# A new order of the work on five engines, and new homes in PSUM, in a one-layer vision transformer

**Profile.** One profiled execution on the slowest core, in us unless ns is written; L12 is line 12 of the kernel. 1 busy time (PEld: TensorE's weight loads), 2 busy tenths in 40 slices (PEclk: granted clock), 3 DMA queues, 4 the chain that ended last, 5 costly groups with the idle time before them and its releaser, 6 DMA issues.

```text
span 112.4 us, 3937 instructions
## 1 busy us (share of the span) xinstructions
PE 105.5 (94%) x1589; PEld 87.3 (78%) x1589; DVE 73.9 (66%) x173; ACT 66.0 (59%) x160; POOL 49.1 (44%) x87
## 2 busy tenths in 40 slices
PE   6997999999999999999999869999998999999990
PEld 4785899989898887787877647687786778888960
DVE  0002279992796989759796969987699386453532
ACT  0352342459165747968762749968866667859430
POOL 2067054900115447924596773347610348074310
PEclk9999999999999999999999999999999999999999
DMA  3999999110000010165504111943200011002122
GB/s 82 302 331 390 400 391 390 69 52 0 0 6 0 3 47 17 35 204 151 172 3 110 42 52 46 229 89 32 30 5 6 3 50 44 5 0 96 52 93 93
DMA packets 8634, 11.59 MB, mean 103 GB/s; under 512 B 1064, under 2 KB 6056, under 8 KB 8616
## 3 DMA queue, kind: packets, MB, share of 16 engines
q1 hardware_dynamic: 8616, 11.34, 31.3%
HBM read 8.98 MB, written 2.36 MB: 101 GB/s over the span
## 4 chain that ended last, share of the span: by engine, by line
PE 85%; DMA 5%; SPq 3%; issue 2%; DVE 1%; ACT 1%
PE psum L785 51%; PE psum L811 10%; PE psum L859 6%; DMA tok_bias<-b_tok 5%; PE psum L805 5%; PE psum L818 4%; PE psum L843 3%; SPq L356 2%; PE psum L903 2%; PE psum L833 2%; PE psum L880 1%; PE psum L917 1%; DVE h L635 1%; PE psum L891 1%; PE psum L929 0%
## 5 line engine op out<-in xcount | busy, mean ns | idle before, releaser
L551 POOL TENSOR_SCALAR var_eps<-moments 128x1 f32<-128x1 f32 x18 | 5.8, 321 | 35.2 <-DVE moments L609 35.1
L785 PE MATMUL psum<-w,y 128*128 128x256 f32 x72 | 18.8, 389 | 0.1
L785 PE MATMUL psum<-y,w 128*128 128x256 f32 (+1 forms) x80 | 17.5, 363 | 0.0
L785 PEld LDWEIGHTS psum<-y,w 128*128 128x128 f32 x80 | 13.8, 190 | 2.3 <-issue 0.6
L635 DVE TENSOR_TENSOR h<-psum,tok_bias 128x256 f32<-128x256 f32 x9 | 3.7, 423 | 16.4 <-DMA tok_bias<-b_tok 8.8
L785 PEld LDWEIGHTS psum<-w,y 128*128 128x128 f32 x72 | 12.6, 190 | 2.5 <-ACT y L507 0.7
L583 POOL TENSOR_TENSOR probs<-probs,row_inv 128x512 f32<-128x512 f32 x8 | 10.0, 1260 | 8.2 <-DVE row_inv L682 8.2
L811 PE MATMUL psum<-tok_parts,pix_parts 128*128 128x256 f32 x90 | 12.1, 289 | 0.0
L811 PEld LDWEIGHTS psum<-tok_parts,pix_parts 128*128 128x128 f32 x90 | 11.2, 191 | 0.1
L554 POOL TENSOR_TENSOR rstd<-var_eps,power 128x1 f32<-128x1 f32 x18 | 10.4, 578 | 1.5
L739 DVE SCALAR_TENSOR_TENSOR mixed<-y,one_less_mu,mixed 128x256 f32<-128x256 f32 (+1 forms) x20 | 8.7, 478 | 1.1 <-ACT mixed L517 1.1
(11 more groups left out here) (79 smaller groups left out, 209.6 us busy)
## 6 DMA issues: line engine op xcount, KB each, us to landing
pix<-patches SPq DMA_DIRECT2D x7, 384.0 KB, 6.6
v_rest<-v_far SPq DMA_DIRECT2D x18, 128.0 KB
start<-first SPq DMA_DIRECT2D x6, 256.0 KB, 4.5
v_far<-v_all SPq DMA_DIRECT2D x9, 128.0 KB, 1.7
out<-h SPq DMA_DIRECT2D x9, 128.0 KB, 1.7
w<-w_k SPq DMA_DIRECT2D x1, 256.0 KB, 6.2
w<-w_q SPq DMA_DIRECT2D x1, 256.0 KB, 6.1
w<-w_v SPq DMA_DIRECT2D x1, 256.0 KB, 6.8
```

What stands on the lines that cost most here:

```text
L551: nc.gpsimd.tensor_scalar(var_eps[:, which, t:t + 1], moments[:, which, t, 1:2], LN_EPS, None, ALU.add).then_inc(eps_added[which], 1)
L785: last = nc.tensor.matmul(result, stationary(f), moving(f), start=f == 0, stop=f == FC - 1)
```

**Old kernel.**

| what | value |
|---|---|
| time, median of 3 runs | 114.84 us (114.19 to 117.2) |
| the profiled execution's own time | 114.22 us |
| its span | 112.4 us |
| TensorE products (PE), busy | 105.5 us, 94% |
| VectorE (DVE), busy | 73.9 us, 66% |
| ScalarE (ACT), busy | 66.0 us, 59% |
| GpSimd (POOL), busy | 49.1 us, 44% |
| granted TensorE clock, mean | 1.00 |
| share of TensorE in the chain that ended last | 85% |

**Reference program.**

```python
h = patches @ W.T + b                                  # (32, 36, 768) -> (32, 36, 256)
n = layernorm(h)
q, k, v = (n @ Wq.T + bq, n @ Wk.T + bk, n @ Wv.T + bv)   # 16 heads of 16
s = where(causal, q @ k.T / sqrt(16), -inf)            # per image and head, 36 x 36
h = h + (softmax(s) @ v) @ Wo.T + bo
n = layernorm(h); prev = n shifted by one token
r = sigmoid((mu_r * n + (1 - mu_r) * prev) @ W_r.T)
k = relu((mu_k * n + (1 - mu_k) * prev) @ W_k.T) ** 2
h = h + r * (k @ W_v.T)
```

**Modification.** The table PLAN gets other numbers: the places of the pieces in the lists of the five engines and of the DMA queue, and the banks of PSUM of TensorE's pieces. No piece is added, removed or altered, and none moves to another engine. The lists below run over the tiles, over the groups, or over the units of two tiles (the ninth tile alone) with two pieces each: the halves of the 256 features for q, k and fk, the keys and the gate for sum. The lists of scalar, gpsimd and sync, and some of vector, are left out.

```diff
--- before.py
+++ after.py
@@ -76,98 +76,98 @@
...
     "vector": {
...
-                "scores": [33, 41, 47, 52, 54, 58, 62, 65],
-                "sums": [45, 48, 51, 56, 64, 72, 76, 85],
-                "turn": [50, 53, 60, 69, 78, 79, 90, 94],
-                "attention": [55, 63, 71, 74, 84, 88, 95, 99],
-                "o": [59, 66, 75, 80, 89, 91, 100, 103, 117],
-                "stats2": [61, 68, 77, 83, 92, 96, 101, 111, 118],
-                "moments2": [67, 70, 82, 87, 93, 97, 107, 113, 120],
-                "rest_scores": [73],
-                "sum": [81, 86, 98, 104, 114, 116, 119, 121, 124, 125],
+                "scores": [38, 42, 44, 47, 54, 61, 69, 76],
+                "sums": [41, 46, 49, 51, 60, 64, 72, 82],
+                "turn": [45, 50, 56, 57, 68, 70, 77, 88],
+                "attention": [53, 59, 63, 66, 75, 78, 86, 94],
+                "o": [62, 67, 73, 83, 84, 91, 96, 98, 116],
+                "stats2": [71, 79, 80, 85, 92, 95, 104, 106, 117],
+                "moments2": [74, 81, 87, 89, 93, 100, 107, 110, 118],
+                "rest_scores": [90],
+                "sum": [97, 99, 105, 111, 112, 114, 119, 121, 124, 126],
...
     "tensor": {
-                "embed": [0, 1, 2, 3, 4, 6, 14, 16, 21],
-                "t1": [5, 7, 13, 15, 19, 22, 27, 30, 44],
-                "v": [8, 28, 31, 37, 38, 41, 52, 53, 63],
-                "k": [9, 10, 18, 20, 25, 33, 34, 42, 55, 56],
-                "q": [11, 12, 24, 26, 32, 35, 43, 46, 48, 49],
-                "score": [17, 23, 29, 36, 40, 45, 50, 54],
-                "attend": [39, 51, 58, 60, 67, 70, 75, 79],
-                "o": [47, 57, 62, 66, 71, 74, 80, 84, 99],
-                "rest_score": [59],
-                "t2": [61, 64, 73, 76, 82, 87, 94, 98, 106],
-                "rest_transpose": [65, 68],
-                "fk": [69, 72, 81, 83, 96, 97, 103, 104, 111, 112],
-                "r": [77, 78, 88, 90, 101, 102, 107, 109, 113],
-                "rest_attend": [85, 86],
-                "fv": [89, 91, 93, 100, 105, 108, 110, 114, 115],
-                "rest_select": [92],
-                "rest_turn": [95],
+                "embed": [0, 1, 2, 3, 4, 5, 7, 16, 34],
+                "t1": [6, 8, 9, 15, 20, 21, 25, 33, 51],
+                "v": [10, 18, 26, 30, 36, 40, 43, 50, 59],
+                "k": [11, 12, 17, 24, 29, 31, 38, 45, 57, 62],
+                "q": [13, 14, 19, 23, 28, 37, 42, 47, 53, 56],
+                "score": [22, 27, 32, 35, 41, 46, 55, 61],
+                "attend": [39, 44, 48, 52, 58, 63, 66, 71],
+                "o": [49, 54, 60, 64, 65, 70, 73, 74, 95],
+                "rest_score": [67],
+                "t2": [68, 69, 72, 76, 84, 85, 89, 94, 102],
+                "rest_transpose": [75, 77],
+                "fk": [78, 80, 86, 87, 93, 98, 103, 105, 110, 111],
+                "rest_attend": [79, 83],
+                "r": [81, 82, 96, 97, 99, 101, 107, 109, 113],
+                "rest_select": [88],
+                "fv": [90, 92, 100, 104, 106, 108, 112, 114, 115],
+                "rest_turn": [91],
     },
...
     "banks": {
-                "embed": [4, 7, 7, 5, 6, 4, 4, 7, 7],
-                "t1": [5, 7, 3, 6, 5, 6, 2, 6, 2],
-                "k": [6, 7, 4, 3, 3, 7, 5, 7, 2, 5],
-                "q": [2, 6, 2, 7, 3, 3, 6, 3, 7, 6],
-                "v": [3, 4, 2, 6, 7, 6, 7, 6, 7],
+                "embed": [5, 4, 4, 6, 7, 2, 5, 4, 5],
+                "t1": [3, 6, 3, 3, 2, 4, 3, 2, 7],
+                "k": [4, 5, 2, 2, 2, 6, 6, 7, 6, 7],
+                "q": [6, 2, 6, 5, 4, 7, 6, 6, 6, 7],
+                "v": [7, 7, 6, 3, 2, 7, 7, 6, 6],
                 "attend": [(2, 3, 4, 5), (2, 3, 4, 5), (2, 3, 4, 5), (2, 3, 4, 5), (2, 3, 4, 5), (2, 3, 4, 5), (2,
             3, 4, 5), (2, 3, 4, 5)],
-                "rest_transpose": [4, 6],
-                "rest_attend": [(7, 6), (5, 4)],
-                "rest_select": [6],
+                "rest_transpose": [4, 5],
+                "rest_attend": [(6, 4), (4, 6)],
+                "rest_select": [5],
                 "rest_turn": [5],
-                "o": [4, 7, 6, 6, 6, 6, 6, 2, 7],
-                "t2": [7, 6, 3, 6, 3, 2, 3, 2, 2],
-                "fk": [7, 7, 7, 5, 6, 4, 5, 7, 6, 4],
-                "r": [7, 6, 3, 6, 2, 3, 4, 7, 3],
-                "fv": [2, 7, 7, 6, 6, 3, 2, 6, 3],
+                "o": [7, 7, 7, 7, 6, 7, 7, 6, 6],
+                "t2": [7, 3, 6, 2, 2, 3, 7, 5, 5],
+                "fk": [3, 5, 7, 2, 7, 5, 7, 5, 7, 6],
+                "r": [2, 7, 4, 3, 2, 6, 4, 3, 7],
+                "fv": [4, 3, 7, 3, 2, 5, 4, 2, 5],
     },
 }
```

More of the change, by code:

```diff
@@ L78 @@
                 "tok_split": [0],
-                "pixels": [1, 2, 3, 6, 10],
[4 rows of a table removed]
[L84 to L96, removed]
+                "pixels": [1, 2, 3, 4, 9],
[4 rows of a table added]
+                "km_last": [15, 26, 33, 46],
+                "exp": [23, 28, 34, 36, 43, 49, 56, 61],
+                "first_heads": [39, 44, 48, 52, 58, 60, 62, 69],
+                "norm2": [63, 64, 68, 71, 76, 83, 90, 94, 106],
+                "y2": [65, 66, 70, 77, 87, 88, 95, 99, 111],
+                "scale": [67, 73, 78, 80, 91, 97, 100, 105, 114, 115],
+                "rest_exp": [72],
+                "rest_probs": [74, 75],
+                "fk": [79, 82, 89, 93, 101, 108, 112, 117, 120, 123],
+                "r": [81, 85, 102, 103, 110, 113, 119, 122, 125],
+                "square": [84, 86, 98, 104, 107, 109, 116, 118, 121, 124],
+                "rest_tokens": [92],
+                "rest_attention": [96],
     },
@@ L99 @@
                 "tok_split": [0],
[L100 to L106, removed]
+                "rstd1": [1, 2, 3, 4, 5, 6, 7, 9, 20],
+                "residual": [8, 10, 13, 14, 15, 16, 17, 23, 39],
@@ L107 @@
+                "even": [11, 12, 18, 19, 21, 22, 29, 36],
+                "rest_q": [24, 25, 26, 27, 28, 30, 32, 33],
+                "rstd2": [31, 35, 37, 38, 40, 41, 42, 43, 45],
+                "zero_mix": [34],
+                "early_out": [44, 46, 47, 48, 49, 50, 51],
     },
     "vector": {
[3 rows of a table removed]
[L112 to L115, removed]
-                "scores": [33, 41, 47, 52, 54, 58, 62, 65],
@@ L117 @@
-                "sums": [45, 48, 51, 56, 64, 72, 76, 85],
-                "turn": [50, 53, 60, 69, 78, 79, 90, 94],
-                "attention": [55, 63, 71, 74, 84, 88, 95, 99],
[3 rows of a table removed]
-                "rest_scores": [73],
-                "sum": [81, 86, 98, 104, 114, 116, 119, 121, 124, 125],
-                "rest_sums": [102],
-                "rest_mask": [105, 106, 108, 110],
-                "fv": [109, 112, 115, 122, 123, 126, 127, 128, 130],
+                "h1": [0, 1, 4, 13, 14, 15, 20, 32, 48],
@@ new lines @@
+                "stats1": [2, 3, 7, 16, 21, 23, 28, 34, 52],
+                "pixels": [5, 6, 9, 19, 35],
+                "moments1": [8, 10, 11, 22, 25, 27, 31, 36, 55],
+                "norm1": [12, 17, 18, 24, 29, 30, 37, 39, 58],
+                "km": [26, 40, 43, 65],
+                "constants": [33],
+                "scores": [38, 42, 44, 47, 54, 61, 69, 76],
+                "sums": [41, 46, 49, 51, 60, 64, 72, 82],
+                "turn": [45, 50, 56, 57, 68, 70, 77, 88],
+                "attention": [53, 59, 63, 66, 75, 78, 86, 94],
[3 rows of a table added]
@@ L128 @@
+                "rest_scores": [90],
+                "sum": [97, 99, 105, 111, 112, 114, 119, 121, 124, 126],
+                "rest_sums": [101],
+                "rest_mask": [102, 103, 108, 109],
+                "fv": [113, 115, 120, 122, 123, 125, 127, 128, 130],
                 "late_out": [129, 131],
@@ L130 @@
     "tensor": {
-                "embed": [0, 1, 2, 3, 4, 6, 14, 16, 21],
[4 rows of a table removed]
-                "score": [17, 23, 29, 36, 40, 45, 50, 54],
-                "attend": [39, 51, 58, 60, 67, 70, 75, 79],
-                "o": [47, 57, 62, 66, 71, 74, 80, 84, 99],
-                "rest_score": [59],
-                "t2": [61, 64, 73, 76, 82, 87, 94, 98, 106],
-                "rest_transpose": [65, 68],
-                "fk": [69, 72, 81, 83, 96, 97, 103, 104, 111, 112],
-                "r": [77, 78, 88, 90, 101, 102, 107, 109, 113],
-                "rest_attend": [85, 86],
-                "fv": [89, 91, 93, 100, 105, 108, 110, 114, 115],
-                "rest_select": [92],
-                "rest_turn": [95],
+                "embed": [0, 1, 2, 3, 4, 5, 7, 16, 34],
[4 rows of a table added]
+                "score": [22, 27, 32, 35, 41, 46, 55, 61],
[10 more added lines that the diff above has]
+                "rest_turn": [91],
     },
     "sync": {
-                "v_out": [0, 1, 2, 3, 5, 8, 10, 12, 13],
-                "rest_v_in": [4, 6, 7, 9, 11, 14, 15, 16, 17],
+                "v_out": [0, 1, 2, 3, 6, 7, 11, 12, 15],
+                "rest_v_in": [4, 5, 8, 9, 10, 13, 14, 16, 17],
```

**Outcome.** Run time went up by 2.0%.

The changed kernel takes 117.02 us (median of 4 runs, 116.94 to 117.88) beside 115.19 us before: a ratio of 1.0205, 95% interval 1.011 to 1.03. It is slower, by about 2%; whether by more than 2% the interval leaves open. The ratio is of the fast runs alone, which leaves out one slow run of the kernel before, of 117.2 us.

A forecast was written before the change was run, and what follows sets the result against it. The prediction took TensorE to bound the kernel: 114.84 us less 1.97 us of old waits plus 2.0 us of new ones is 114.87, with smaller waits perhaps going too, so 114.5 us, 8 times in 10 within 112.5 to 117.3.

The forecast's parts named there:

- TensorE bounds the kernel, and only its waits can change: Whole kernel: almost all the chain of waits is TensorE's; products keep their shapes, so only TensorE waits come or go.
- The three largest waits of before go, 1.97 us: Where attention meets the second half: 1.00 us within an attend, 0.59 within rest_attend, 0.38 for ScalarE to empty v(8) go.
- The new order brings 2.0 us of its own: New TensorE waits around the last attention groups, for attention(6), o(6) and attention(7), give back 2.0 us.
- 0.8 for attention(6): The second t2 transpose takes bank 3, held by attend(6), so it waits for attention(6) and two evictions, 0.8 us.
- 0.8 for o(6): o(6) shares bank 7 with o(5) and must wait for it, VectorE's rest_scores coming before o(5): 0.8 us.
- 0.4 for attention(7): o(7) needs attention(7), which stands behind further statistics on VectorE: another 0.4 us.
- Sum: 114.5 us: Whole kernel: 114.84 - 1.97 + 2.0 = 114.87 us; smaller old waits, some tenths, may go as well, so 114.5 us.
- The way to a slower end: Last three groups: VectorE cannot keep up with shorter softmax distances, about 1 us wait each, 117.5 us; slower by over 2% 0.26.

**Why the prediction was wrong.**

**The cause of the slower time.** TensorE's instructions come in blocks of 256 records (a record is a weight load, a product or a semaphore instruction), and in the new order two block ends in a row fall into small products. In the profiled execution this cost 0.71 us one record from the end of attend(6) and 2.09 us four products from the end of rest_score, 2.80 us in all; in the kernel before, waits of the same kind were 1.00 us in attend(3) and 0.59 us in rest_attend, 1.59 us. With the order untouched, and the stream shifted by 192 records (103 small products on zeros in place of 7 of the 17 warm-up products), the changed kernel took 114.85 us, a ratio to the kernel before of 1.0036 [0.9991, 1.0081] in place of 1.0205 [1.011, 1.03]. So of the 2% almost all goes with the place of the block ends. An order decides not only how the waits of the engines line up, but also which products meet a block end. The other way round, the kernel before, shifted by 160 records in the same way, took 119.01 us, a ratio of 1.0428 [1.0288, 1.0569], with its order untouched too. The same kind of edit made one kernel faster and the other slower, so neither the added products nor the start, 0.4 to 0.5 us later in both, explains it. What the order would be worth without any such wait, no run shows: the kernel before has its 1.59 us, and the shifted kernel had a wait of 1.65 us in its profile.

**What shows that it is the blocks.** In all eight profiles, every wait above 0.5 us inside a piece, and the two between a transpose and the product behind it in the kernel before with 160 instructions more, stand ahead of one of the records 1985, 2241, 2497 and 3009, multiples of 256 apart, whichever product that record was: with 128 instructions more, the wait of the changed kernel moved from four products ahead of the end of rest_score to the middle of it. Each wait ended 1.24 to 1.50 us after a transfer of 16384 B on the instruction queue had landed. The places without a wait bear this out: of the 96 block changes of the eight profiles that follow such a transfer, none came sooner than 1.24 us after it had landed. In 76 TensorE entered the block more than 1.50 us after the landing, and there no gap between records exceeds 0.21 us; the 13 gaps above 0.5 us are all among the other 20. The Trainium skill, "Runtime: NRT & Kernel Launch", section "Instruction fetch mechanics", describes refills in blocks of 16 KiB, 256 instructions, fetched while the block before is executed, and calls the cost of a block's end mostly hidden. These traces agree on the block and its size, and 83 of the 96 block changes show no gap above 0.5 us; but at the other 13 TensorE waited 0.36 to 2.09 us, and there the measurement decides.

**Why small products meet it.** In the changed kernel TensorE entered one block at 67.39 us, the next at 71.57 us and the one after at 75.50 us: 4.18 and 3.93 us a block, where the wait is included. Eight records of a dense o piece last 0.86 us, but the 128 of an attend last 0.84 us and the 256 of rest_score 1.3 to 1.5 us. The block that TensorE entered at 71.57 us holds little but rest_score (249 of its 256 records) and is used up in 1.65 us (71.57 to 73.22 us); TensorE then stood still until 75.50 us. The transfer for the block from 75.50 us on began at 72.88 us, 1.3 us after the block change at 71.57 us; the next one began 2.5 us after its block change. What sets that delay, these traces do not show, and with it the shift by 192 instructions cleared the block end in one profile and not in another.

**The prediction, step by step.**

- *TensorE bounds the kernel, and only its waits can change.* Right in the first part: the dense end stayed full. The second missed the clock: with 3.41 us at the lower level, TensorE's busy time rose from 105.5 to 107.6 us, 2.1 of the 3.6 us between the spans; the other 1.5 us are idle time, of which the waits at block ends make 1.2 (2.80 less 1.59).
- *The three largest waits of before go, 1.97 us.* This step failed: it counted waits at block ends as waits that an order removes, and the sum had no term for new ones. Two of the three, 1.00 and 0.59 us inside an attend and inside rest_attend, I took for waits that a better spacing of the attends would remove. The profile names no releaser for them, "issue", and no semaphore stands between those products. They left their places, as the block ends now fell on other products, and 2.80 us came in their stead. The third, 0.38 us in the chain for ScalarE to empty v(8), did go, but it was never worth its length: TensorE ran a rest_transpose for 0.60 us meanwhile, and of its 1.31 us of idle time from 64 to 72 us only 0.12 us are not the 1.00 us and 0.19 us right ahead of the same attend.
- *The new order brings 2.0 us of its own: 0.8 for attention(6), 0.8 for o(6), held up by VectorE's rest_scores ahead of o(5), 0.4 for attention(7).* Too large, and partly in other places. In the one profile of the new order without a wait above 0.5 us at a block end (shifted by 192 records with larger products, which put the second pair of embeddings 1.8 us later; 115.52 us in all) TensorE waited 0.24 us for ScalarE to copy out a transposed tile and, as forecast, 0.40 us for attention(7); the wait for attention(6) did not appear. The one of o(6) for o(5)'s eviction did so only with rest_score moved behind dense work, at 0.70 us.
- *Sum: 114.5 us.* It had no term for the block ends, and these took the time to 117.02 us. That the changed kernel with its stream shifted took 114.85 us, close to the sum, is luck: the sum took off 1.59 us that the order does not remove as such, and gave back 2.0 us of which 0.64 us came.
- *The way to a slower end: VectorE cannot keep up with the shorter softmax distances.* That is not what happened, and that its 117.5 us lies near the measured 117.02 us is luck. In 64 to 72 us VectorE worked 7.21 of 8 us, but TensorE's wait there, 0.71 us, lies between products with no semaphore; in 72 to 80 us it was busy for 4.00 of 8 us and sat 1.8 us waiting for rest_score. (The distance was miscounted by one: nine pieces lie between score(7) and attend(7), not ten, beside 24 before.)

**What stays open.** Behind the wait of 2.09 us the granted clock fell to the lower level for 3.41 us, in which two products of 256 columns, each recorded as two halves, took 2.08 us in place of 1.10. But the one run of the changed kernel at a full clock took 117.09 us and two at 0.985 took 116.94 us, so its runs do not show what the fall costs in the end. With rest_score moved behind dense work the two runs at a full clock took 117.48 and 117.51 us and the two below it 118.15 and 118.88 us. A loss does not need the fall: the kernel before, shifted by 160 records with larger products, took 118.24 and 119.13 us in its two runs at a full clock. Less its start, 1.9 us later, these are an estimated 116.3 and 117.2 us, beside 113.91 to 114.31 us for the unshifted kernel near a full clock. Nor does the fall need one long block wait: with rest_score moved it came after 0.70 us of block wait and 1.47 us of waiting for ScalarE. And not every wait brings it: after 1.65 us in the profile of the changed kernel shifted by 192 records the clock stayed up.

**What to carry to other kernels.**

Where a wait stands inside a run of products that share no semaphore and the profile names no releaser, count TensorE's records to it: waits whose records are multiples of 256 apart point to the instruction stream. Here they moved when the stream was shifted, with the order and the banks untouched; no run tried to remove them by other means than a shift or a move in TensorE's own order. An order with stages of many small products is worth comparing at several offsets of the stream, since 160 instructions that do nothing cost one kernel 4% here and 192 gave the other back nearly 2%. To spread small products by dense ones works on this wait, but the dense pieces must be ready: moving rest_score behind two transposes and an o piece removed 2.09 us and brought 1.47 and 0.70 us of other waits.

**What was not expected of the hardware.**

TensorE can run dry of instructions: 3322 records in 112 us look far from a limit, yet a block of 256 used within 1.65 us ended in 2.09 us of standstill, and the wait ended 1.24 to 1.50 us after the transfer had landed, in 13 cases over 7 profiles. How long the transfer takes to begin varies: in the changed kernel shifted by 192 records it began 1.5 us after the block change ahead of rest_score in one profile and 3.2 us in another, and only the second had a wait above 0.5 us there.
